# Attention stage of a hybrid block: narrow heads with tokens on the partitions, wide heads' probabilities as the stationary side

## The chip, the cores and the metric

The kernel runs on one core of one Trainium2 chip. The metric is the device time of one execution in microseconds (us). The core has TensorE (PE in the profile, with its weight loads as PEld), VectorE (DVE), ScalarE (ACT), GpSimd (POOL) and the DMA queues (SP issues most of them). Each engine works through its own list of instructions in order; they meet through semaphores.

## The reference

The input x holds 16 sequences of 256 tokens of 128 channels. Four layers follow each other, each as `x = x + layer(layernorm(x))`: attention (A), a routed feed-forward layer (B), a test-time-training layer (C) and the feed-forward layer again (D). Only A is changed here. It has 16 heads of 8 channels, its values are its keys, and each head sees a causal window of `max(4, 128 // 2**h)` keys:

```python
q, k = split(x @ Wqk + bqk); v = k
mask = (j <= i)[None] & (j > i - windows[:, None, None])
att = softmax(where(mask, q @ k.T / sqrt(8), -inf))
out = att @ v                                    # per head
gates = softmax(x @ Wgate + bgate)               # one gate per token and head
return (out * gates[..., None]).reshape(...) @ Wproj + bproj
```

Heads 0 to 4 have windows of 128, 64, 32, 16 and 8 keys and are called wide; the other eleven see four keys and are called narrow.

## The kernel before

Two sequences (512 tokens) are one pair, and eight pairs are worked through one after the other, each through A, B, C and D. Weights stay in SBUF. The order of work on every engine is written by hand: one function per stage and engine, with waits on counting semaphores. A pair's stage ends for the next one with `x_new`, which DVE's addition of the residual raises (L1326 in attention). The norm of the next pair's input is made under the end of D.

Attention before, in the order of the code:

- PE projects keys and queries of the wide heads, twice over for two halves of the partitions (L603, L604), and then keys and queries of all heads with the channels on the partitions (L605, L607). ACT copies them out of PSUM. POOL adds the projection's bias to x (L1530); it may do so only when the last pair's output has left, as both use the buffer `xb`.
- Wide heads, for each sequence b. `scores(b)`: masks and scores with queries on the partitions (L596, L626). `maxima(b)` on DVE takes the row maxima (L1235 to L1239). `lowered(b)` on PE: it transposes them (L650), DVE's `max_row(b)` subtracts them from the queries (L1245), and PE makes the scores again, lowered and with keys on the partitions (L596, L660, L665). ACT takes the exponentials in two parts (`wide_probs`, L998). `weighted(b)` multiplies the values, widened to 128 columns with a block of ones for the denominators, as the stationary side with the probabilities as the moving side (L687, L689).
- Narrow heads: channels on the partitions, tokens along the free side. POOL multiplies the queries by the keys shifted by 0 to 3 tokens (L1537); PE sums eight channels of a head and adds the mask (`shifted(b)`, L638, L642); DVE takes maxima and subtracts (`narrow_scores(b)`, L1251, L1252); ACT exponentials (L993); POOL multiplies by the shifted keys (L1543); DVE sums (`narrow_sums(b)`, L1258 to L1264) and divides (`narrow_finish(b)`, L1269, L1270).
- Gates: logits come with the wide heads' values by token (L697). DVE and ACT make the softmax, spread it to the channels, and PE transposes it (L713).
- End: DVE multiplies by the gates (L1276, after the wide heads' reciprocals L1286), PE projects (L720), DVE adds (L1326) and takes the next norm's statistics.

`keep_clock` issues matmuls whose result nobody reads (L551). `PS` is PSUM with its eight banks, `region` one SBUF buffer that holds the stages' tiles.

Of the kernel before, what the change touches and what calls it, by code (L numbers as in the profile page):

```python
# [8 lines left out]
P = 128  # L9
PAIRS = BATCHES // 2  # L10
# [14 lines left out]
NOT = -1e30  # L25
SCALE = float(np.float32(1.0 / math.sqrt(HD)))
# [10 lines left out]
def shape_constants():  # L37
# [24 lines left out]
    shift = np.zeros((1, NARROW, TOKENS), np.float32)  # L62
    for n in range(NARROW):
        shift[0, n, :NARROW - 1 - n] = NOT
    pick = np.zeros((P, 3, WIDE), np.float32)
    for g in (0, 64):
# [7 lines left out]
        "c_sum8": np.where(rows[:, None] // HD == rows[None, :] // HD, np.float32(SCALE), 0).astype(np.float32),  # L74
# [4 lines left out]
        "c_shift": shift.reshape(1, NARROW * TOKENS).astype(b16),  # L79
# [5 lines left out]
def hybrid_block(nc, t, out, layers="ABCD"):  # L85
# [9 lines left out]
    sum8 = sb("sum8", [P, P])  # L95
    band, bandT = sb("band", [P, QC], bf16), sb("bandT", [P, QC], bf16)
    onehot = sb("onehot", [3 * E, MT * P], bf16)
    shiftmask = sb("shiftmask", [1, NARROW * TOKENS], bf16)
    onesb = sb("onesb", [P, P], bf16)
    pick, pickb = sb("pick", [P, 3, WIDE]), sb("pickb", [P, WIDE])  # L100
    wqk, wgv, wproj = sb("wqk", [P, 2 * CH]), sb("wgv", [P, HEADS + WIDE * HD]), sb("wproj", [P, CH])
    wtwice, btwice, bq_wide = sb("wtwice", [P, 2, 2, 64]), sb("btwice", [P, 2]), sb("bq_wide", [P, 1])
    bqk = sb("bqk", [P, 2])
    bk_rep, bgate_rep, bproj_rep = sb("bk_rep", [P, WIDE * HD]), sb("bgate_rep", [P, HEADS]), sb("bproj_rep", [P, CH])
# [25 lines left out]
    pair_p, pair_w = sb("pair_p", [P, PT]), sb("pair_w", [P, PT])  # L130
# [12 lines left out]
    kpad = rg("A", 2 * (TOKENS + 4)).rearrange("p (b n) -> p b n", b=2)  # L143
    qT = rg("A", PT)
    q_wide, q_max = rg("A", PT), rg("A", PT)
    k_wide = rg("A", WIDE * PT).rearrange("p (h n) -> p h n", h=WIDE)
    prod = [rg("A", NARROW * TOKENS) for _ in range(2)]
    prob = prod
    wprob = [rg("A", NARROW * TOKENS) for _ in range(2)]
    rden = rg("A", PT)  # L150
    top = [rden[:, b * TOKENS:(b + 1) * TOKENS] for b in range(2)]
    at["F"] = at["A"]
    probT = rg("A", QC)
    probT_end = at["A"]
    VW = WIDE * (P + HD)
    v_wide = rg("A", 4 * VW).rearrange("p (n w) -> p n w", n=4)
    rowmax = rg("A", 4 * 64).rearrange("p (b n h) -> p b n h", b=2, n=2)
    num, den = rg("A", PT), rg("A", PT)
    gatedT = rg("A", PT)
    gl, ge = rg("A", CHUNKS * HEADS), rg("A", CHUNKS * HEADS)  # L160
    gm, gs = rg("A", CHUNKS), rg("A", CHUNKS)
    gexp = rg("A", CHUNKS * CH)
# [3 lines left out]
    tiles = [b[:, k * PT:(k + 1) * PT] for b in prod + wprob for k in range(2)] + [num, den, gatedT, gexp]  # L166
    hid, sg = tiles[0:BLOCKS], tiles[BLOCKS:BLOCKS + 3]
# [28 lines left out]
    def heads(ap):  # L196
# [22 lines left out]
    small = [(identb, t["c_identb"]), (sum8, t["c_sum8"]), (sum64, t["c_sum64"]),  # L219
             (band, t["c_band"]), (bandT, t["c_bandT"]), (onehot, t["c_onehot"]), (shiftmask, t["c_shift"]),  # L220
             (pick.rearrange("p a h -> p (a h)"), t["c_pick"]),
             (wqk, t["L0_attn_a_Wqk"]), (wgv[:, 0:HEADS], t["L0_attn_a_Wgate"]), (wproj, t["L0_attn_a_Wproj"]),
             (wgv[:, HEADS:HEADS + WIDE * HD], t["L0_attn_a_Wqk"][:, CH:CH + WIDE * HD]),
# [5 lines left out]
             (bqk[:, 0:1], t["L0_attn_a_bqk"][0:CH].unsqueeze(1)), (bqk[:, 1:2], t["L0_attn_a_bqk"][CH:2 * CH].unsqueeze(1)),  # L229
             (bk_rep, t["L0_attn_a_bqk"][CH:CH + WIDE * HD].partition_broadcast(P)),  # L230
# [218 lines left out]
    def key_presets(engine):  # L449

        engine.memset(kpad[:, :, 0:3], 0.0)
        return engine.memset(rowmax, 0.0)

    def value_presets(engine, step, count):

        engine.memset(v_wide, 0.0).then_inc(step, 1)
        engine.wait_ge(step, count)
        for h in range(WIDE):
            last = engine.memset(v_wide[:, :, h * P + 64 + h * HD:h * P + 64 + (h + 1) * HD], 1.0)
        return last  # L460

    first_presets, x_in, x_out = sem("first_presets"), sem("x_in"), sem("x_out")
    with nc.Block() as block:  # L463
        @block.vector
        def _(dve):
            key_presets(dve).then_inc(x_out, 1)
# [1171 lines left out]
```

## Time and profile before

| | |
|---|---|
| median of three runs | 1596.23 us (1591.12 to 1598.66) |
| profiled execution | 1594.21 us, its span 1592.2 us |
| busy share of the span | PE 90%, PEld 61%, DVE 73%, ACT 43%, POOL 28% |
| granted TensorE clock, mean | 0.976 |
| chain that ended last, by engine | PE 71%, DVE 18%, ACT 3%, POOL 2% |

The span is what the profiler saw of the program; the execution's own time is 2.0 us longer. A granted clock of 1.00 is 2.4 GHz and 0.50 is 1.2 GHz. Busy shares are means over the whole span. The chain goes back from the last instruction, at each step to whatever released it.

### The profile page before, as it was taken

How to read it: one execution, taken by the hardware profiler on the slowest of the kernel's cores; microseconds unless marked ns; L12 is line 12 of the kernel's file. 1: busy time of each engine (PE TensorE's matmuls, PEld its weight loads, DVE VectorE, ACT ScalarE, POOL GpSimd, SP SyncE). 2: the span in 40 equal slices, each digit the busy share in tenths (PEclk: the TensorE clock that was granted, in tenths of full speed). 3: DMA queues.
4: the chain of work that ended last, by engine and by line, in shares of the span. 5: the costliest groups of instructions: out<-in, count | busy, mean ns of one | idle time of the engine just before them, and what ended most of it. 6: DMA issues, size and time to landing. Idle time of an engine off the chain costs nothing.

```text
span 1592.2 us, 27089 instructions
## 1 busy us (share of the span) xinstructions
PE 1433.7 (90%) x10389; PEld 969.2 (61%) x10389; DVE 1166.8 (73%) x3100; ACT 689.3 (43%) x1255; POOL 441.3 (28%) x692
## 2 busy tenths in 40 slices
PE   3489989999899998899998998989989999899998
PEld 2256665666666666566665666666665666666665
DVE  2777876869767796767767787676866779666785
ACT  3234543345433553336543455334543355432652
POOL 2120442125230351304412044112422025130351
PEclk9699999999999999999999999999999999999999
DMA  7000000000000000000000000000000000000000
GB/s 202 7 1 1 2 8 7 1 1 2 8 8 1 1 2 7 7 1 1 2 14 1 1 1 8 8 1 1 1 8 8 1 1 2 8 7 1 2 2 7
DMA packets 21583, 13.95 MB, mean 9 GB/s; under 512 B 8352, under 2 KB 20304, under 8 KB 21456
## 3 DMA queue, kind: packets, MB, share of 16 engines
q1 hardware_dynamic: 17136, 7.30, 1.8%
q10 hardware_dynamic: 3808, 3.46, 0.7%
q8 instruction: 82, 1.34, 0.3%
q0 software_dynamic: 512, 1.48, 0.3%
q14 instruction: 45, 0.37, 0.1%
HBM read 10.13 MB, written 2.10 MB: 8 GB/s over the span
## 4 chain that ended last, share of the span: by engine, by line
PE 71%; DVE 18%; ACT 3%; POOL 2%; issue 2%; DMA 0%; SPq 0%; POOLq 0%; DVEq 0%
PE PS L752 10%; PE PS L589 9%; PE PS L831 7%; PE PS L591 6%; PE PS L590 6%; PE PS L826 6%; PE PS L882 4%; PE PS L551 3%; PE PS L861 2%; PE PS L743 2%; PE PS L871 2%; PE PS L810 2%; DVE region L1269 2%; POOL region L1543 2%; DVE region L1252 1%
## 5 line engine op out<-in xcount | busy, mean ns | idle before, releaser
L752 PE MATMUL PS<-wdT,region 128*128 128x128 f32 x1152 | 163.7, 286 | 18.9 <-DVE region L1412 9.9
L752 PEld LDWEIGHTS PS<-wdT,region 128*128 128x128 f32 x1152 | 138.7, 191 | 55.5 <-DVE region L1420 20.6
L1018 ACT ACTIVATE region<-PS 128x512 f32<-128x512 f32 x144 | 86.3, 599 | 146.8 <-PE PS L591 146.7
L831 PEld LDWEIGHTS PS<-Wst,region 128*64 128x64 f32 x1792 | 95.5, 136 | 84.9 <-issue 42.5
L1420 DVE TENSOR_TENSOR region<-region,PS 128x512 f32<-128x512 f32 x128 | 88.0, 687 | 63.2 <-PE PS L743 63.2
L831 PE MATMUL PS<-Wst,region 128*64 128x128 f32 x1792 | 122.6, 279 | 0.0
L1579 POOL TENSOR_TENSOR region<-region,s 128x512 f32<-128x512 f32 x64 | 66.8, 1044 | 196.7 <-DVE s L1487 196.7
L1054 ACT ACTIVATE region<-PS 128x512 f32<-128x512 f32 x128 | 76.5, 598 | 99.0 <-PE PS L831 98.9
L1412 DVE TENSOR_TENSOR region<-region,PS 128x512 f32<-128x512 f32 x144 | 98.0, 680 | 28.4 <-ACT region L1018 27.1
L1449 DVE TENSOR_REDUCE var<-region 128x8 f32<-128x512 f32 x128 | 86.9, 679 | 41.8 <-ACT region L1054 41.8
L826 PE MATMUL PS<-Est,sum 128*128 128x512 f32 x224 | 115.2, 596 | 0.0
L1048 ACT ACTIVATE Wst<-PS 64x512 f32<-64x512 f32 x128 | 75.9, 593 | 45.6 <-PE PS L861 42.8
L1589 POOL TENSOR_TENSOR Est<-Est,region 128x512 f32<-128x512 f32 x64 | 82.0, 1281 | 40.5 <-DVE region L1500 40.5
L882 PE MATMUL PS<-wo,outT 128*128 128x128 f32 x512 | 76.3, 296 | 11.7 <-ACT outT L1038 11.7
L1038 ACT ACTIVATE region<-PS 128x512 f32<-128x512 f32 x128 | 75.7, 598 | 25.7 <-PE PS L591 19.5
L551 PE MATMUL PS<-band,identb 128*128 128x512 bf16 x265 | 78.3, 443 | 7.5 <-PEq L463 7.5
L968 ACT ACTIVATE std<-mv,eps_ln 128x4 f32<-128x4 f32 (+1 forms) x24 | 7.2, 298 | 177.6 <-DVE mv L1170 177.6
L1569 POOL TENSOR_TENSOR x<-x,beo_rep 128x512 f32<-128x512 f32 x8 | 10.2, 1270 | 257.4 <-DVE xn L1178 257.4
L882 PEld LDWEIGHTS PS<-wo,outT 128*128 128x128 f32 x512 | 67.0, 204 | 18.7 <-ACT outT L1038 15.9
L1595 POOL TENSOR_TENSOR region<-x,xn 128x512 f32<-128x512 f32 x16 | 20.3, 1269 | 200.5 <-DVE xn L1178 200.5
L1530 POOL TENSOR_TENSOR region<-x,bproj_rep 128x512 f32<-128x512 f32 x8 | 10.1, 1265 | 218.8 <-DMA out<-region 214.9
L1543 POOL TENSOR_TENSOR region<-region 128x256 f32<-128x256 f32 x64 | 45.7, 744 | 84.8 <-ACT region L993 84.8
(310 smaller groups left out, 3592.7 us busy)
## 6 DMA issues: line engine op xcount, KB each, us to landing
x<-L_attn_a_x SPq DMA_DIRECT2D x16, 128.0 KB, 2.7
out<-region SPq DMA_DIRECT2D x16, 128.0 KB, 2.4
region<-L_attn_b_wq ACTq DMA_DIRECT2D x1, 512.0 KB, 5.1
region<-L_ffn_Wg SPq DMA_DIRECT2D x1, 512.0 KB, 6.3
region<-L_ffn_Wu SPq DMA_DIRECT2D x1, 512.0 KB, 15.6
region<-L_attn_b_wk ACTq DMA_DIRECT2D x1, 512.0 KB, 8.6
region<-L_ffn_Wd SPq DMA_DIRECT2D x1, 512.0 KB, 21.7
region<-L_attn_b_wv ACTq DMA_DIRECT2D x1, 512.0 KB, 11.4
```

The lines of the kernel that those rows point to most:

```text
L551: pe.matmul(PS[:, bank, :], identb, band[:, 0:512], start=True, stop=True)
L589: pe.matmul(o, lhs[:, 0], rhs[:, 0], start=start, stop=False)
L590: pe.matmul(o, lhs[:, 1], rhs[:, 0], start=False, stop=False)
L591: return pe.matmul(o, lhs[:, 0], rhs[:, 1], start=False, stop=True)
L752: last = pe.matmul(PS[:, 0, c * P:(c + 1) * P], hid[k][:, c * P:(c + 1) * P], wdT[:, order[k], :], start=(k == 0 and c == 0), stop=(k == B ...
L826: pe.matmul(o, sum64, Est[:, half(n)], start=True, stop=False, skip_group_check=True)
L831: last = pe.matmul(o[b * CHUNK:(b + 1) * CHUNK, h * P:(h + 1) * P], xT[:, hp, a:a + CHUNK], Wst[:, b, hp, :], start=False, stop=True, skip ...
L882: last = pe.matmul(o[:, 0:CH], outT[:, h, :], wo[:, h, :], start=(h == k and not first and n != LAST), stop=(h == k + 3 and n != LAST - 1))
L1018: act.activation(sg[k % 3], PS[:, 2 + k % 2, :], ACT.Silu).then_inc(S["sg_ready"], 1)
L1412: dve.tensor_tensor(hid[k], sg[k % 3], PS[:, 4 + k % 2, :], ALU.mult).then_inc(S["t_done"], 1)
L1420: dve.tensor_tensor(hid[k], hid[k], PS[:, 6 + k % 2, :], ALU.mult).then_inc(S["hid_ready"], 1)
L1449: dve.reduce_sum(col(dst, n), heads(src), AX.X).then_inc(S[ready], 1)
```

## The change

**Wide heads.** `weighted(b)` turns its sides: each 128x128 block of probabilities is now the stationary side, and the values (eight channels and a one for the denominator, 9 columns) move. The result has tokens on the partitions. Banks 5 and 6 hold it.

**Narrow heads.** A new buffer `xpad` holds the normed input with three zero columns ahead of each sequence. For each of the four blocks of 128 tokens `by_token(k)` on PE multiplies the input, shifted by 3, 2 and 1 tokens, with the narrow heads' key weights, and unshifted with `wtok`: keys, wide heads' values, gate logits and queries. So the shifted keys come out of the projection with tokens on the partitions (`token`). POOL adds the query bias and multiplies queries and keys, DVE sums eight channels (`narrow_scores(k)`), and maxima, exponentials, denominators and gates are then small tiles of 44 numbers a token block and partition. POOL multiplies the weights into the keys, DVE sums over the four shifts (`narrow_out(b)`). The value bias is a fifth term.

**End.** Gates are multiplied into the denominators' reciprocals; the finished head outputs are transposed by PE, copied by ACT and projected.

With it go `shifted`, `narrow_sums`, `narrow_finish`, `gated`, the two projections of all heads, the gates' transposes and the presets that POOL wrote in D.

```diff
-                pe.matmul(PS[:, 7, :], wqk[:, CH:2 * CH], xnT, start=True, stop=True).then_inc(S["k_ps"], 1)
-                pe.wait_ge(S["kw_ready"], at("kw_ready", 1))
-                pe.matmul(PS[:, 5, :], wqk[:, 0:CH], xnT, start=True, stop=True).then_inc(S["q_ps"], 1)
+                def by_token(k):
+
+                    if k == 1:
+                        pe.wait_ge(S["kw_ready"], at("kw_ready", 1))
+                    if k >= 2:
+                        pe.wait_ge(S["tok_ready"], at("tok_ready", k - 1))
+                    o = PS[:, 7 - k % 2 * 2, :]
+                    a = k % 2 * P
+                    for n in range(NARROW - 1):
+                        pe.matmul(o[:, n * NC:(n + 1) * NC], xpad[:, k // 2, a + n:a + n + P], wtok[:, 0:NC], start=True, stop=True)
+                    a += NARROW - 1
+                    pe.matmul(o[:, KEYS - NC:TOK], xpad[:, k // 2, a:a + P], wtok, start=True, stop=True).then_inc(S["tok_ps"], 1)
...
                 def weighted(b):
...
-                        pe.matmul(o, v_wide[:, 2 * b, h * P:(h + 1) * P], probT[:, old:old + TOKENS],
-                                  start=(h == 0), stop=(h == WIDE - 1), skip_group_check=True)
...
+                    def old(h, k):
+                        a = (512 + h * TOKENS if h < 4 else 3 * 512 + P) + k * P
+                        return pe.matmul(o[:, k, h, :], probT[:, a:a + P], values[:, 2 * b, h, :], start=h == 0, stop=k == 0,
+                                         skip_group_check=True)
...
+                by_token(0)
                 scores(0)
-                shifted(0)
+                by_token(1)
+                by_token(2)
                 lowered(0)
-                pe.wait_ge(S["shift_free"], at("shift_free", 1))
-                shifted(1)
-                pe.wait_ge(S["probT_ready"], at("probT_ready", 2))
+                by_token(3)
                 scores(1)
                 pe.wait_ge(S["v_ready"], at("v_ready", 1))
+                pe.wait_ge(S["tok_ready"], at("tok_ready", 4))
                 weighted(0)
                 lowered(1)
...
                 weighted(1)
-                keep_clock(0, 5)
+                pe.wait_ge(S["narrow_out"], at("narrow_out", 2))
+                out_transposed(0, 0)
+                out_transposed(1, 0)
+                keep_clock(0, 3)
...
+                by_token(1)
+                by_token(2)
                 wide_probs(0)
+                by_token(3)
+                act.wait_ge(S["gate_arg"], at("gate_arg", 1))
+                act.activation(gn, gl, ACT.Exp).then_inc(S["gate_exp"], 1)
+                act.wait_ge(S["narrow_arg"], at("narrow_arg", 1))
+                act.activation(score, score, ACT.Exp, scale=SCALE).then_inc(S["narrow_exp"], 1)
                 wide_probs(1)
...
+                narrow_scores(0)
                 maxima(0)
                 max_row(0)
...
+                narrow_scores(1)
+                narrow_scores(2)
+                gates()
                 maxima(1)
+                scored = mark(narrow_scores(3))
+                narrow_maxima(scored)
                 max_row(1)
+                wide_finish(0, slice(0, 2), 1)
+                narrow_weights()
+                narrow_out(0)
+                narrow_out(1)
+                wide_finish(1, slice(0, 1), 2)
+                wide_finish(1, slice(1, 2), 3)
...
+                for k in range(4):
+                    pool.wait_ge(S["tok_ready"], at("tok_ready", k + 1))
+                    link(pool.tensor_tensor(token[:, k, TOK - NC:TOK], token[:, k, TOK - NC:TOK], bq_rep, ALU.add))
+                    pool.tensor_tensor(qk[:, k].rearrange("p (n w) -> p n w", n=NARROW),
...
+                pool.wait_ge(S["narrow_ready"], at("narrow_ready", 1))
                 for b in range(2):
...
+                    part = slice(2 * b, 2 * b + 2)
+                    pool.tensor_tensor(weights[:, part, 0:KEYS].rearrange("p t (m d) -> p t m d", d=HD),
```

In the rows of the order that follow, a line number is that of the kernel they are taken from; what stands in brackets is the semaphore waited for.

DVE at the start of a pair's attention, before: the wide keys (L1226), the maxima, `max_row(0)` and the gates.

```order
L1226 TENSOR_SCALAR region<-PS,pick,pickb 128x256 [waits kw_ps,presets]
L1226 TENSOR_SCALAR region<-PS,pick,pickb 128x256 x4
L1235 TENSOR_REDUCE region<-PS 128x4 [waits s_ps]
L1239 TENSOR_REDUCE region<-PS 128x1
L1245 TENSOR_TENSOR region<-region,PS 128x256 [waits maxT_ps]
```

The same place after; L1255 is `narrow_scores`, L1240 to L1244 the maxima, L1250 `max_row(0)`.

```order
L1233 TENSOR_SCALAR region<-PS,pick,pickb 128x256 [waits kw_ps]
L1233 TENSOR_SCALAR region<-PS,pick,pickb 128x256 x4
L1255 TENSOR_REDUCE region<-region 128x44 [waits qk_ready]
L1240 TENSOR_REDUCE rowmax<-PS 128x4 [waits s_ps]
L1244 TENSOR_REDUCE rowmax<-PS 128x1
L1250 TENSOR_TENSOR region<-region,PS 128x256 [waits maxT_ps]
L1255 TENSOR_REDUCE region<-region 128x44 [waits qk_ready] x2
```

One sum, which waits for POOL's first product, has moved ahead of the maxima.

PE between `scores(1)` and `lowered(1)`, before: the end of the scores (L626), the value products, the first transpose of the maxima.

```order
L626 MATMUL PS<-region 128x256
L687 MATMUL PS<-region 128x256 [waits probT_ready,v_ready,shift_w]
L689 MATMUL PS<-region 128x128
L687 MATMUL PS<-region 128x256 [waits probT_ready]
L650 MATMUL PS<-ident,rowmax 64x128 [waits max_ready]
```

The same place after; L632 is the end of the scores, L682 and L687 the value products, L645 the transpose.

```order
L632 MATMUL PS<-region 128x256
L682 MATMUL PS<-values,region 128x9 [waits probT_ready,tok_ready,v_ready]
L682 MATMUL PS<-values,region 128x9
L687 MATMUL PS<-values,region 128x9
L682 MATMUL PS<-values,region 128x9 x2
L682 MATMUL PS<-values,region 128x9 [waits probT_ready]
L645 MATMUL PS<-ident,rowmax 64x128 [waits max_ready]
```

Ten matmuls of 128 and 256 columns have become fifteen of 9 columns.

DVE after `max_row(1)`, before: sums of the narrow heads, then reciprocals and products.

```order
L1245 TENSOR_TENSOR region<-region,PS 128x256 [waits maxT_ps]
L1258 TENSOR_TENSOR pair_p<-region 128x512 [waits prob_ready]
L1260 TENSOR_TENSOR pair_w<-region 128x512 [waits prod_ready]
L1269 RECIPROCAL region<-region 128x256 [waits n_sums]
L1269 RECIPROCAL region<-region 128x256 [waits wide_copied,dve_step]
L1286 RECIPROCAL region<-PS 40x128 [waits pv_ps]
```

The same place after: the narrow heads' maxima ahead of `max_row(1)` (L1276 to L1278), then `wide_finish(0)` (from L1300), `narrow_weights` (L1284 to L1287) and `narrow_out` (L1292).

```order
L1276 TENSOR_TENSOR region<-region,edge 3x2x44 [waits dve_step]
L1278 TENSOR_TENSOR region<-region 128x176 [waits dve_step]
L1250 TENSOR_TENSOR region<-region,PS 128x256 [waits maxT_ps]
L1300 RECIPROCAL region<-PS 128x10 [waits pv_ps]
L1284 TENSOR_REDUCE region<-region 128x44 [waits gate_ready,narrow_exp]
L1287 TENSOR_TENSOR region<-region 128x176 [waits dve_step]
L1292 TENSOR_REDUCE region<-region 128x2x88 [waits weights_ready] x2
```

The reciprocals are of 5 to 44 numbers a partition in place of 128 and 256, and `max_row(1)` has three small operations of the narrow heads ahead of it.

## Rows read from the trace of the kernel before

**Rows 1.** The page's first lines: span; busy us, share, instructions by engine.

```profile
span 1592.2 us, 27089 instructions
PE 1433.7 (90%) x10389; PEld 969.2 (61%) x10389; DVE 1166.8 (73%) x3100; ACT 689.3 (43%) x1255; POOL 441.3 (28%) x692
```

**Rows 2.** Timeline, pair four: attention's first and last instruction (start us, us, engine line).

```profile
638.64 1.09 PE L603 MATMUL PS<-xnT,wtwice 128*128 128x256 f32 x4
...
676.87 0.42 DVE L1326 TENSOR_TENSOR x<-region,PS 128x256 f32<-128x256 f32 x1 [0.37 <-PE PS L720]
```

**Rows 3.** Chain of waits, 638 to 684 us: shares by line, then pieces (start, us).

```profile
by line: PE PS L551 10.2%; DVE region L1269 7.7%; POOL region L1543 6.8%; POOL region L1537 5.7%; DMA out<-region 5.5%; DVE region L1252 5.3%; DVE region L1251 5.0%; PE PS L638 4.7%; DVE region L1286 4.2%; issue 3.0%; DVE pair_w L1260 2.8%;
...
652.54 1.24 DVE region L1252
...
654.94 3.12 POOL region L1543 x4
...
667.47 1.76 DVE region L1269
...
672.41 0.97 DVE region L1286
...
676.83 4.06 PE PS L551 x13
```

**Rows 4.** Timeline, attention of pair four and the router behind it.

```profile
642.81 0.98 PE L596 MATMUL PS<-band,identb 128*128 128x512 bf16 x5
...
642.90 1.26 POOL L1530 TENSOR_TENSOR region<-x,bproj_rep 128x512 f32<-128x512 f32 x1 [30.83 <-DMA out<-region]
...
645.63 1.10 PE L697 MATMUL PS<-wgv,xnT 128*128 128x56 f32 x8
645.76 0.69 DVE L1235 TENSOR_REDUCE region<-PS 128x4 f32<-128x512 f32 x1 [3.96 <-PE PS L626]
...
647.76 0.42 DVE L1239 TENSOR_REDUCE region<-PS 128x1 f32<-128x256 f32 x1
...
649.17 0.66 PE L650 MATMUL PS<-ident,region 128*64 128x128 f32 x8
...
651.88 0.81 PE L665 MATMUL PS<-region 64*128 64x256 f32 x5
...
659.47 0.70 PE L687 MATMUL PS<-region 128*128 128x256 f32 x2
...
664.22 0.66 PE L650 MATMUL PS<-ident,region 128*64 128x128 f32 x8 [1.21 <-DVE region L1239]
...
666.93 1.83 ACT L998 ACTIVATE region<-PS 128x1024 f32<-128x1024 f32 x2 [3.05 <-PE PS L660]
...
682.45 0.97 PEld L727 LDWEIGHTS PS<-gateT,xnT 128*128 128x128 f32 x8 [0.53 <-ACT xnT L971]
```

**Rows 5.** Stretches: PE, PEld, DVE, ACT, POOL busy us (x); granted clock.

```profile
672.60:674.60 2.00, 0.60 (x5) 0.52 (x4) 1.90 (x4) 0.00 (x0) 0.00 (x0) 1.00 0.00 0
674.60:676.60 2.00, 1.08 (x6) 0.87 (x5) 1.79 (x6) 0.00 (x0) 0.00 (x0) 0.80 0.00 0
676.60:678.60 2.00, 2.00 (x7) 0.76 (x5) 1.30 (x8) 0.33 (x2) 0.00 (x0) 0.50 0.00 0
```

**Rows 6.** Groups of instructions, whole run: busy us, mean ns of one.

```profile
L1484 DVE TENSOR_REDUCE s<-region 128x8 f32<-128x512 f32 x64 | 43.9, 686 | 2.2
L1569 POOL TENSOR_TENSOR x<-x,beo_rep 128x512 f32<-128x512 f32 x8 | 10.2, 1270 | 257.4 <-DVE xn L1178 257.4
L1579 POOL TENSOR_TENSOR region<-region,s 128x512 f32<-128x512 f32 x64 | 66.8, 1044 | 196.7 <-DVE s L1487 196.7
L1576 POOL TENSOR_TENSOR ra<-rs,eta 128x8 f32<-128x8 f32 x64 | 13.1, 204 | 37.0 <-DVE rs L1474 36.2
L603 PE MATMUL PS<-xnT,wtwice 128*128 128x256 f32 x32 | 8.7, 395 | 0.0
L604 PE MATMUL PS<-xnT,wtwice 128*128 128x512 f32 x16 | 8.2, 592 | 0.0
```

More of the change, by code:

```diff
@@ L447, in hybrid_block @@
     xout = out.rearrange("(i b) (c n) d -> i b n c d", b=2, n=CHUNK)
[L449 to L462, printed above, removed]
+    x_in, x_out = sem("x_in"), sem("x_out")
     with nc.Block() as block:
-        @block.vector
-        def _(dve):
-            key_presets(dve).then_inc(x_out, 1)
         @block.gpsimd
         def _(pool):
-            value_presets(pool, first_presets, 1)
+            pool.memset(xpad[:, :, 0:NARROW - 1], 0.0)
+            pool.memset(rowmax, 0.0)
+            pool.memset(values, 1.0)
         @block.sync
@@ new lines, in weighted @@
+                    pe.wait_ge(S["probT_ready"], at("probT_ready", 2 * b + 1))
+                    for h in range(2):
+                        old(h, 0)
+                        old(h, 1)
+                        own(h)
+                    pe.wait_ge(S["probT_ready"], at("probT_ready", 2 * b + 2))
+                    for h in range(2, WIDE):
+                        last = old(h, 0)
+                    if b:
+                        last.then_inc(S["pv_ps"], 1)
+                    for h in range(2, WIDE):
+                        old(h, 1)
+                        last = own(h)
@@ L691, in weighted, with out_transposed @@
                     last.then_inc(S["pv_ps"], 1)
+                def out_transposed(k, b):
+                    return pe.transpose(PS[:, 7 - 3 * k, b * P:(b + 1) * P], heads_out[:, 2 * b + k, :], ident)
+                by_token(0)
                 scores(0)
-                pe.wait_ge(S["k_ready"], at("k_ready", 1))
-                for n in range(CHUNKS):
-                    a = n * (HEADS + WIDE * HD)
-                    last = pe.matmul(PS[:, 7, a:a + HEADS + WIDE * HD], xnT[:, n * P:(n + 1) * P], wgv, start=True, stop=True)
@@ L717, in attention @@
+                out_transposed(0, 0)
+                out_transposed(1, 0)
+                keep_clock(0, 3)
                 for k in range(2):
[L718 removed]
+                    pe.wait_ge(S["heads_ready"], at("heads_ready", 2 + k))
+                    out_transposed(k, 1).then_inc(S["outT_ps"], 1)
+                for k in range(2):
+                    pe.wait_ge(S["outT_ready"], at("outT_ready", 1 + k))
                     for c in (2 * k, 2 * k + 1):
[L720 removed]
+                        last = pe.matmul(PS[:, 3 - k, c * P:(c + 1) * P], heads_outT[:, c * P:(c + 1) * P], wproj, start=True, stop=True)
@@ L1319, in attention @@
-                for k in range(2):
-                    wide_finish((2 * k, 2 * k + 1))
-                    gated(1, (2 * k, 2 * k + 1))
+                wide_finish(0, slice(0, 2), 1)
[4 more added lines that the diff above has]
+                wide_finish(1, slice(1, 2), 3)
                 for k in range(2):
```

322 lines of the change are left out of this document (140 added, 182 removed).

## Prediction

> **What bounds the kernel now.** I read the page first: PE is busy 90% of the span [rows 1], but that is an average over four stages in each of eight pairs, and only the first, the attention, is changed. So I took the fourth pair's attention from the timeline: from its first matmul at 638.64 to the end of the addition that hands on the new x, at 677.29 [rows 2], 38.65 us. Everything later in the pair waits for that addition, and the next pair's attention for this pair's end; so what the stage loses comes off the total eight times. Then the chain of waits through it [rows 3]. The reader is to see that it is no PE chain. Its first 5 us wait for the old output to leave (POOL's addition L1530 starts at 642.90, when that DMA lands); then it runs through POOL products, DVE maxima, subtractions and sums of the narrow heads (L1537, L1251, L1252, L1543, L1258), and at the end through DVE reciprocals (L1269, L1286: 1.76 and 0.97 us a piece), with PE idle between bursts. By the shares in the first row of [rows 3] the lines that the change deletes there (L1269, L1543, L1537, L1252, L1251, L638, L1286, L1258) hold 42% of 46 us, 19.4 us. They are not simply won: other work takes their place.
>
> **The change part by part, as one new chain for this pair.** Prices first. DVE: 512 elements 0.686 [rows 6], 1024 elements 1.24 (L1252) [rows 3], so about 0.15 us and 1.05 ns an element; a reciprocal 1.76 for 256 (L1269), some 6 ns an element. POOL: 8 elements 0.204, 512 elements 1.270 with two full operands and 1.044 with one operand spread over the inner elements [rows 6], so 0.19 us and 2.1 or 1.7 ns an element. PE: a fp32 matmul is two instructions; 256 more columns cost 0.197 us each (L604 against L603) [rows 6], and where there are few columns the weight loads pace them: eight with 16 columns have their loads in 0.97 us, so one each (0.97 - 0.19) / 7 = 0.111 us (L727) [rows 4].
>
> 1. Start. Two whole projections (L605, L607) go, four token products come, each six small instructions at 0.111 and two of 232 columns at 0.193: 1.06 us. The first scores are ready about 644.4 instead of 645.7, but this is worth nothing: DVE now has a sum ahead of the maxima that waits for POOL, and behind that wait stand maxima and max_row, and behind them PE's lowered(0). POOL's first product can't start before L1530 ends, 644.17 (1.26 us after 642.90) [rows 4]. Addition of 88 (0.37), product of 352 (0.93, or 0.77 by the cheaper row), a link: 645.55. DVE sum of 352 (0.52): 646.1. Maxima as now 2.42 (645.76 to 648.18) [rows 4]: 648.5.
> 2. lowered(0) starts there; now it starts at 649.17, because PE first did shifted(0), which goes. Here 0.6 us are won. It takes 3.5 as before (649.17 to 652.69) [rows 4]: 652.0.
> 3. Now PE waits for L1252 and does shifted(1) before it turns to scores(1). After: token product 1.06, scores 2.82 (642.81 to 645.63) [rows 4]: 655.9, against 659.47 now (L687) [rows 4]. POOL has the three other products done by then; they cost nothing as long as ACT's copies come early (each some 0.6). The fourth copy stands behind both exponentials on ACT and feeds the gates, whose values PE waits for; they are due at about 655.0, 0.9 us ahead of need.
> 4. Value products: 15 matmuls of 9 columns, 30 instructions at 0.111, 3.33 us; now the same work takes about 3.3. PE gains nothing: it loads 30 blocks of weights instead of streaming columns. 659.25.
> 5. lowered(1): maxima(1) end at 658.5, so PE waits no more for them (now L650 waits until 664.22). On DVE the narrow heads' sum, mask, maximum and subtraction (0.52, 0.2, 0.33, 0.33) stand ahead of max_row(1), which ends at 660.4, while PE still lays masks: no cost, with 0.4 us to spare. PE done at 662.7; the first exponential starts 2.71 after the start (664.22 to 666.93) [rows 4] and takes 0.95: 662.95. Second value products 3.33: 666.3.
> 6. Beside it the narrow path: wide_finish(0) 0.65, four small DVE operations 1.35, two POOL products of 704 elements (1.36 to 1.68 each), the last DVE sum of 880 (1.07). From 660.4 this ends at 666.3 to 666.9. I take 666.6, so both paths meet, and 0.3 us is PE's new wait for narrow_out.
> 7. Tail: two transposes and three clock matmuls, two small finishes (1.25), transpose, ACT copy (0.4), projection, addition, statistics, addition: 3.8 us, 670.4. The reciprocals of 256 and 128 columns, gate transposes and gated products go.
>
> Gain at full clock: 677.3 - 670.4 = 6.9 us a pair, 55 us in all. Setup and the other stages I count at nothing: the removed presets lie on POOL under the FFN, and at the start DVE waits for x.
>
> **The clock is the unknown price.** In the tail now PE is busy 0.60 and 1.08 of 2 us, and the granted clock falls from 2.4 to 1.2 GHz, 0.80 and then 0.50 of full [rows 5]. There it costs little: behind it stand 13 clock matmuls of 512 columns, which take 4.06 us instead of 13 x 512 / 2.4 GHz = 2.77, 1.3 lost, partly under the norm. The value products will look busy, yet 9 columns are 9 x 0.77 = 7 ns of array work in each 111. They stand twice in the pair, and lowered(1), which must not be slow, lies between. No row shows whether such work holds the clock. Bounds: nothing, or lowered(1), the second products and the tail at half speed (3.5 + 3.3 + 0.65 + 0.4 + 1.5 = 9.4 us). I take two falls a pair, each costing 1.7, half of a lowered(): nearest to the 1.3 of that row. Net 6.9 - 3.4 = 3.5 us a pair, 28 us: 1594.2 (the profiled execution) becomes 1566; the median of the runs is 2.0 above it, so 1568.
>
> The Trainium skill (TensorE: Matmul & The Clock Gate, Part 4: PE-mode transpose) says that transposes do not lift the clock as ordinary matmuls do, so that not all that a trace counts as busy holds it; no run here shows that yet. By the rows' busy time alone the forecast would be that of rival B, by this rule it is the one above.
>
> **Rivals.**
> B. The clock holds, or its falls hit only stretches where PE waits for DVE. For: PE counts as busy from 649 to 654 and again to 667 in the new chain. Against: the fall in [rows 5] came behind two rows in which PE was busy 1.7 of 4 us. 1596.2 - 55 = 1541.
> C. Slower: the low clock lasts from the first value products to the end of the clock matmuls in every pair. 9.4 - 6.9 = 2.5 us lost a pair: 1616. It decides from a loss of 6.9 on. Against it: lowered(1) is dense work and should bring the clock back before the second products.
> D. POOL's products with three- and four-dimensional patterns cost twice what plain rows show. Then the first one delays maxima(0) by 1.3, the last two the end by 3.4 (narrow_out, not PE, is last), and 1 us of the clock's loss shows besides: 6.9 - 5.7 = 1.2 a pair: 1587. For: no row has such a pattern; L1579 with its spread operand speaks against.
>
> **How the numbers follow.** Forecast 0.50, with its own range 1552 to 1582 (a loss by the clock of 1.7 to 5.2 us); B 0.22; C 0.08; D 0.20. The range runs from B's 1541 to 1594, where D with more clock loss ends. About 0.5% (8 us) is what a measurement tells from no change: faster takes the forecast, B and two fifths of D, 0.80; the same 0.12, the rest of D; slower 0.08, C.
>
> **What would show it.** Step 1: POOL's 88-addition right behind L1530, DVE's first sum ahead of the maxima ending near 646. Step 4: thirty loads at 0.11, or 0.22 if the clock is low. Steps 5 and 6: PE's wait for narrow_out under 1 us, the last sum at about 28 us from the stage's start. The stage as a whole 32 us at full clock, 35 as forecast. The rows of granted clock decide between forecast, B and C; POOL's mean for 704 elements decides D. I am wrong if the clock stays up through the stage, or if other stages move.

## The result, and the profile after

The changed kernel takes 1552.4 us (median; 1549.4 to 1552.9), the kernel before beside it 1595.8 (1591.1 to 1598.7): ratio 0.9727, 95% interval 0.9701 to 0.9754. The forecast was 1568 in a range of 1541 to 1594, and faster. So the direction and the range held, but the sum did not come out the way it was written: the attention gave less than forecast, and stages that I had put at nothing gave the rest.

I cut the two profiled executions at the same places (first matmul of the attention, end of the second L1326, first router matmul, first matmul of the next stage) and added up over the eight pairs, in us:

| stretch | before | after | change |
|---|---|---|---|
| start of the program to the first attention matmul | 72.0 | 68.9 | -3.1 |
| attention | 306.5 | 287.4 | -19.1 |
| norm behind the attention | 40.9 | 32.8 | -8.2 |
| first feed-forward layer and the norm behind it | 265.0 | 265.0 | 0.0 |
| TTT layer and the norm behind it | 669.2 | 665.1 | -4.1 |
| second feed-forward layer to the next pair | 238.6 | 231.7 | -6.9 |

The parts make up the 41.4 us between the spans, 1592.2 [rows 1] and 1550.8. Here are the page's first lines of the changed kernel.

```profile
span 1550.8 us, 27308 instructions
...
PE 1427.9 (92%) x10597; PEld 1002.0 (65%) x10597; DVE 1103.3 (71%) x3058; ACT 681.1 (44%) x1263; POOL 398.6 (26%) x585
```

PE is busy for a larger share of a shorter span, DVE and POOL have lost the reciprocals, products and presets. Now the timeline of pair four's attention in the changed kernel (it starts at 621.96), the rows that answer to the numbered steps.

```profile
621.96 1.09 PE L593 MATMUL PS<-xpad,wtwice 128*128 128x256 f32 x4
...
626.18 1.26 POOL L1538 TENSOR_TENSOR region<-x,bproj_rep 128x512 f32<-128x512 f32 x1 [32.82 <-DMA out<-region]
...
627.40 0.37 POOL L1543 TENSOR_TENSOR region<-region,bq_rep 128x88 f32<-128x88 f32 x1
...
628.81 0.52 DVE L1255 TENSOR_REDUCE region<-region 128x44 f32<-128x352 f32 x1 [3.70 <-POOL region L1544]
...
631.71 0.66 PE L645 MATMUL PS<-ident,rowmax 128*64 128x128 f32 x8 [1.69 <-DVE rowmax L1244]
...
632.30 1.00 PE L585 MATMUL PS<-bandT,identb 128*128 128x128 bf16 x10
...
637.66 0.99 POOL L1544 TENSOR_TENSOR region<-region 128x352 f32<-128x352 f32 x1
637.79 1.05 DVE L1264 TENSOR_TENSOR values<-region,bk_rep 128x160 f32<-128x160 f32 x1
...
639.14 0.61 PE L682 MATMUL PS<-values,region 128*128 128x9 f32 x4
...
643.18 1.78 PE L585 MATMUL PS<-bandT,identb 128*128 128x128 bf16 x10
...
645.84 2.78 POOL L1554 TENSOR_TENSOR region<-region 128x704 f32<-128x704 f32 x2 [5.52 <-DVE region L1287]
...
647.28 3.80 DVE L1292 TENSOR_REDUCE region<-region 128x176 f32<-128x880 f32 x2 [1.52 <-POOL region L1554]
...
652.69 0.67 PE L707 MATMUL PS<-ident,region 128*128 128x128 f32 x2
...
657.03 2.97 PE L540 MATMUL PS<-band,identb 128*128 128x512 bf16 x13
657.44 0.40 DVE L1326 TENSOR_TENSOR x<-region,PS 128x256 f32<-128x256 f32 x1
```

The reader is to see four things. POOL's 88-addition stands right behind L1538 and DVE's first sum behind POOL, with PE waiting 1.69 us behind the maxima, as step 1 said. The ten mask matmuls of lowered(1) take 1.78 us at 643.18; the same ten in lowered(0), at 632.30, took 1.00. The two last sums take 3.80 us, not twice 1.07. And PE reaches L707 at 652.69, 1.6 us after the last sum has ended (651.08), so PE is last here, not the narrow path. The clock says why; these are stretches of the same pair (columns: the stretch's length, then busy us and count of PE, PEld, DVE, ACT, POOL, then the granted clock, DMA share, GB/s).

```profile
638.00:640.00 2.00, 2.00 (x16) 1.27 (x12) 1.93 (x6) 0.16 (x1) 1.13 (x2) 1.00 0.00 0
640.00:642.00 2.00, 2.00 (x20) 2.00 (x19) 2.00 (x6) 0.00 (x0) 0.32 (x1) 1.00 0.00 0
642.00:644.00 2.00, 2.00 (x20) 1.69 (x21) 1.86 (x7) 0.35 (x1) 0.00 (x0) 0.80 0.00 0
644.00:646.00 2.00, 2.00 (x14) 1.56 (x13) 1.63 (x6) 0.00 (x0) 0.16 (x1) 0.50 0.00 0
...
648.00:650.00 2.00, 1.93 (x18) 1.96 (x18) 2.00 (x2) 0.74 (x1) 0.62 (x1) 1.00 0.03 8
650.00:652.00 2.00, 2.00 (x11) 2.00 (x12) 1.54 (x4) 0.00 (x0) 0.00 (x0) 0.51 0.00 0
```

In the first two rows, which hold the first value products from 639.14 on, PE counts as busy for the whole 2 us; then the clock falls to half, from 2.4 to 1.2 GHz. In the second burst, which starts at 648.08, it falls again, not behind the burst but in its middle. Two falls in this pair are what the forecast had taken. In pair four of the kernel before it fell once in the attention, in the tail [rows 5].

### The profile page after: what moved, and what is told of

It reads as the page before. It is cut to its first block, busy times and chain, and to the rows that moved or that the text cites. A ratio compares the mean times of both kernels' runs of the same rounds, so it can differ in the third digit from the quotient of the medians.

```text
span 1550.8 us, 27308 instructions
## 1 busy us (share of the span) xinstructions
PE 1427.9 (92%) x10597; PEld 1002.0 (65%) x10597; DVE 1103.3 (71%) x3058; ACT 681.1 (44%) x1263; POOL 398.6 (26%) x585
## 4 chain that ended last, share of the span: by engine, by line
PE 80%; DVE 8%; ACT 3%; issue 1%; DMA 1%; POOL 1%; SPq 0%; POOLq 0%
PE PS L763 10%; PE PS L578 9%; PE PS L842 7%; PE PS L580 7%; PE PS L579 6%; PE PS L837 6%; PE PS L893 4%; PE PS L540 3%; PE PS L872 3%; PE PS L682 2%; PE PS L882 2%; PE PS L754 2%; PE PS L821 2%; PE PS L585 2%; PE PS L660 1%
## 5 line engine op out<-in xcount | busy, mean ns | idle before, releaser
L540 PE MATMUL PS<-band,identb 128*128 128x512 bf16 x249 | 70.1, 423 | 6.4 <-PEq L454 6.4
L1538 POOL TENSOR_TENSOR region<-x,bproj_rep 128x512 f32<-128x512 f32 x8 | 10.1, 1262 | 236.0 <-DMA out<-region 229.8
L578 PE MATMUL PS<-xnT,wgT 128*128 128x512 f32 x144 | 66.2, 460 | 2.7
L1588 POOL TENSOR_TENSOR region<-region,ra 128x512 f32<-128x512 f32 x64 | 66.7, 1042 | 5.0
```

The source lines that it names most:

```text
L540: pe.matmul(PS[:, bank, :], identb, band[:, 0:512], start=True, stop=True)
L578: pe.matmul(o, lhs[:, 0], rhs[:, 0], start=start, stop=False)
```

## The experiments

Each kernel was timed against the kernel before, in three rounds. Stage times are those of the profiled execution, cut as in the table above. The wide value products come first, since the rest is read against them.

**Wide value products.** Only the moving side grows; per head the nine wanted columns lie at 99 h, the other columns of the block are the neighbours' and are not read.

```diff
-    matmul(o[:, k, h, :], probT[:, a:a + P], values[:, 2 * b, h, :], ...)        # 9 columns
+    matmul(o[:, k, h, :], probT[:, a:a + P], wide[:, 2 * b:2 * b + 2, :], ...)   # 90 columns
```

> The changed kernel, but each value product streams 90 columns (the values of all five heads of two blocks of tokens) instead of 9 and only the 9 that belong to the head are read afterwards; the number of weight loads, of instructions and all waits stay. The clock theory: the granted clock falls because the value products stream almost nothing, and what it takes from the attention is half-speed work in lowered(1), the second products and the tail. Then the falls behind the value products go; the attention takes 33.0 to 33.8 us a pair instead of 35.9 (the narrow path, whose last sum ends 29.1 us from the stage's start, becomes the bound), the norm behind it stays at 3.8, and the time is 1531 to 1538. Rival (the narrow path, POOL's products and DVE's two sums of 1.95 us, already sets the stage's length, and the low clock only fills waits): no change, 1549 to 1556. Second rival (ten times the columns cost PE time, since 90 columns take longer than a weight load): thirty products at 0.14 or more, 2 x 0.9 us a pair slower where the clock did not matter, 1566.

1530.0 us, ratio 0.9606 (0.9592 to 0.9620), just below the 1531 to 1538 of the clock theory: the theory holds, and the first rival falls. The attention takes 32.92 us in pair four instead of 35.89, the norm behind it 3.81. The stretches of the wide kernel that answer to those above (its pair four starts 1.8 us earlier):

```profile
636.00:638.00 2.00, 2.00 (x16) 1.22 (x13) 1.93 (x6) 0.26 (x1) 1.14 (x2) 1.00 0.00 0
638.00:640.00 2.00, 2.00 (x21) 2.00 (x20) 2.00 (x6) 0.00 (x0) 0.51 (x1) 1.00 0.00 0
640.00:642.00 2.00, 2.00 (x25) 1.71 (x24) 1.87 (x6) 0.35 (x1) 0.00 (x0) 1.00 0.00 0
642.00:644.00 2.00, 2.00 (x25) 1.78 (x22) 1.83 (x7) 0.45 (x1) 0.00 (x0) 1.00 0.00 0
```

PE's busy time and the weight loads read the same to a few hundredths in the first two rows; the clock of the next two is 1.00 instead of 0.80 and 0.50. The second rival falls too: the first thirty value instructions run from 637.33 until lowered(1) starts at 640.84, 3.51 us, against 3.45 with nine columns (639.14 to 642.59). And with the clock held the narrow path is last, as expected of it:

```profile
649.38 0.44 PE L708 MATMUL PS<-ident,region 128*128 128x128 f32 x2 [1.11 <-DVE region L1293]
```

**Maxima first.**

```diff
-    narrow_scores(0); maxima(0); max_row(0)
+    maxima(0); narrow_scores(0); max_row(0)
```

> The changed kernel, but DVE takes maxima(0) ahead of the sum narrow_scores(0), which now stands between maxima(0) and max_row(0). The theory of step 1 (the maxima, and behind them PE's lowered(0), wait for POOL's first product and so for the old output's DMA): in pair four the maxima begin at about 5.8 us from the stage's start instead of 7.3, PE's wait of 1.69 us ahead of lowered(0) shrinks to about 0.2, and the stage is 1.3 to 1.6 us shorter in each pair, 1540 to 1542; more, to 1536, if the fall of the clock that three pairs show at 11 us goes with the wait. Rival (something else ends last, the narrow path through POOL or the exponentials): lowered(0) is earlier, the end of the stage is not, 1550 to 1555.

1548.5 us, ratio 0.9720 (0.9695 to 0.9744), which cannot be told from the changed kernel's 0.9727. Here my expectation missed and the rival did not hold either. PE's wait ahead of lowered(0) is down to 0.20 us and the eight attentions are 7.6 us shorter (279.8), but the norms are 1.8 and the TTT layers 5.2 us longer, at a mean granted clock of 0.950 instead of 0.960. The 7.6 are not the step of 1.5 us a pair that I had expected. In pair four the value products start 15.70 us after the stage's start instead of 17.18, and still end at 30.89, where they ended at 30.88: the low clock behind the first products lasts about twice as long, by the granted clock of the 2 us stretches, and takes the step back. The gain is that of pairs three and eight (33.1 and 32.9 us instead of 37.9 and 37.8), less 2.9 in pair one. The profiled execution is the slowest of this kernel's four (1543.8 to 1551.7), so its stages show the poorer end of them.

**Presets back.** One memset, into a buffer that nobody reads, behind POOL's addition in the last feed-forward layer.

```diff
+    else:
+        pool.memset(spare, 0.0)      # 128 x 2720
```

> The changed kernel with one more POOL instruction in the last feed-forward stage of each pair: a memset of 128 x 2720 into a buffer that nobody reads, at the place where the kernel before had its memset of v_wide. The theory (this memset stretched DVE's TENSOR_SCALAR in the routing, 0.93 instead of 0.20 us, and with it the start of the stage, and its removal is what I counted at nothing): the instruction is back at about 0.9 us, the stage is 0.8 to 1.0 us longer in each pair, 1558.5 to 1561. Rival (the stage is shorter because of where the attention's work left the clock or the queues): TENSOR_SCALAR stays at 0.20, 1550 to 1555.

1559.3 us, ratio 0.9783 (0.9763 to 0.9803), above the changed kernel's interval; the last feed-forward layers take 236.9 us instead of 231.7, 0.65 a pair where I had expected 0.8 to 1.0. The timelines of the three kernels there, before, after, and with the memset back:

```profile
609.29 2.37 POOL L456 MEMSET region<- 128x2720 f32 x1
...
610.78 0.93 DVE L1340 TENSOR_SCALAR region<-region 128x64 f32<-128x64 f32 x1 [0.59 <-ACT region L1013]
```

```profile
594.85 0.20 DVE L1340 TENSOR_SCALAR region<-region 128x64 f32<-128x64 f32 x1 [0.88 <-ACT region L1022]
```

```profile
598.36 2.36 POOL L1606 MEMSET spare<- 128x2720 f32 x1
599.90 0.87 DVE L1341 TENSOR_SCALAR region<-region 128x64 f32<-128x64 f32 x1 [0.88 <-ACT region L1023]
```

This addition of a constant to 64 elements takes 0.20 us alone. Beside the memset it ends at 611.71 and 600.77, 0.05 us after the memset (611.66 and 600.72): it waits for POOL to finish. The page SBUF — State Buffer of the Trainium skill (Who interferes with whom) calls the ports that VectorE and GpSimd share an exclusive lock, held for a whole instruction; these rows agree. Of the 6.9 us by which the layer got shorter, this one memset explains 5.2. The other 1.7 are presets too: in the kernel before two shorter memsets (0.10 and 0.31 us) stand ahead of the long one, so that it ends 0.3 us later in most pairs. Summed over the eight pairs the addition takes 8.48 us in the kernel before, 6.75 with the one memset and 1.60 without, steps of 1.7 and 5.2.

**The kernel before, with its clock held in the tail.**

```diff
-    keep_clock(0, 5)
+    keep_clock(0, 11)
     for k in range(2):
+        if k:
+            keep_clock(0, 3)
```

> The kernel before, with eleven clock matmuls instead of five ahead of the two projections at the attention's end and three more between them; nothing else. The clock theory of the norm behind the attention (5.1 us in the kernel before and 3.8 in the changed one, because in the kernel before the clock falls in the last 1.5 us of the attention and the thirteen clock matmuls of the norm run at half speed, while in the changed kernel the fall comes earlier and is over by then): the norm takes 3.8 to 4.0, seven pairs gain 1.1 to 1.7 us, 1584 to 1588. Rival (the norm is shorter in the changed kernel because of less work on DVE or ACT around it): norm still near 5.1, 1594 to 1600.

1578.0 us, ratio 0.9910 (0.9895 to 0.9925), more than expected. The norms take 31.3 us instead of 40.9, 3.91 in every pair; the attention wins 1.9 and the TTT layer 2.3. The norm's clock matmuls, which took 4.06 us [rows 3], in this kernel and then the stretches of its tail:

```profile
673.07 2.97 PE L551 MATMUL PS<-band,identb 128*128 128x512 bf16 x13
```

```profile
672.00:674.00 2.00, 1.73 (x11) 1.00 (x10) 1.90 (x8) 0.00 (x0) 0.00 (x0) 1.00 0.00 0
674.00:676.00 2.00, 2.00 (x12) 0.98 (x11) 1.57 (x11) 1.33 (x2) 0.00 (x0) 1.00 0.00 0
```

So all but 0.8 of the 8.2 us that the norm won by the change are the clock's: with the clock held it takes 3.91 us in the kernel before and 3.81 in the changed one. The old kernel dropped the clock just ahead of the norm; the new one drops it earlier and in five pairs of eight has it back by then (2.97 us for the same thirteen matmuls in the row of the changed kernel above), while in the other three the norm still takes 4.5 to 4.7.

**The last sum as three additions**, in the changed kernel and in the wide one.

```diff
-    dve.reduce_sum(heads_out, weights "p t (n w) -> p t w n", X)
+    dve.tensor_tensor(w[0:176], w[0:176], w[176:352], ALU.add)        # 352 elements
+    dve.tensor_tensor(w[0:88], w[0:88], w[88:176], ALU.add)           # 176
+    dve.tensor_tensor(heads_out, w[0:88], w[352:440], ALU.add)        # 176
```

> The changed kernel with its narrow values unchanged; only DVE's last sum over five terms (880 elements read in strides of 88, 1.95 us each) becomes three additions of rows that lie together (352, 176 and 176 elements, 0.52, 0.33 and 0.33 by the rows of before, 1.2 to 1.5 with the links). The theory (in the changed kernel PE ends last: in pair four the last sum ends at 651.08 and PE comes to the transposes behind it at 652.69, since half of its second products run at the low clock): the narrow path is 1 to 1.5 us shorter and the time is unchanged, 1549 to 1555. Rival (the narrow path ends the stage): 1.0 to 1.5 us a pair, 1540 to 1545. A third possibility, that additions on DVE that lie beside POOL's products are stretched as the addition of the value bias was (1.05 us instead of 0.32), would show as additions of 1 us and more, and no gain either.

> The kernel with the wide value products (90 columns instead of 9, the attention 32.93 us where the clock holds, 1530.0) and the last sum as three additions. The theory: with the clock held PE ends its second products at 648.3 of its pair four and waits 1.11 us for the second sum; that wait goes nearly whole, 0.9 to 1.1 us a pair, 1521 to 1524. If the additions are stretched beside POOL's second product to three times their length, the first sum takes 3 us or more and the gain is nothing or a loss, 1529 to 1540.

1558.9 us, ratio 0.9789 (0.9753 to 0.9825), and 1532.7, ratio 0.9649 (0.9616 to 0.9682): no gain in either. In the first the attentions are even 5.4 us longer at a mean clock of 0.952. In the second the third possibility holds for the first of the two sums:

```profile
642.41 2.77 POOL L1558 TENSOR_TENSOR region<-region 128x704 f32<-128x704 f32 x2 [5.59 <-DVE region L1288]
643.85 1.71 DVE L1294 TENSOR_TENSOR region<-region 128x352 f32<-128x352 f32 x1 [1.52 <-POOL region L1558]
...
646.23 0.52 DVE L1294 TENSOR_TENSOR region<-region 128x352 f32<-128x352 f32 x1
```

The addition takes 0.52 us alone and 1.71 beside POOL's second product; it ends 0.38 us behind that product's end (645.18). What the second sum wins the first one loses. In the unfavourable pairs of the second kernel the clock fell in the attention as well (34.4 us against 32.8), so that its time says less than its rows.

**Wide products and maxima first; and all four edits,** the fourth being the value bias in two additions, which takes L1264 out of the gates' chain.

```diff
+    value_bias(0)                      # tokens of the first half, ahead of gates()
     gates(); maxima(1); ...; max_row(1)
+    value_bias(1)                      # tokens of the second half
```

> The kernel with the wide value products and with maxima(0) ahead of the first narrow sum. On the changed kernel alone the maxima first gave 1548.5 instead of 1552.4: its stage shrank by about 1 us but the norm behind it and the TTT stage grew, by low clock. The theory: with the clock held nothing gives the gain back; lowered(0) starts 1.3 to 1.5 us earlier, the falls that two pairs of the wide kernel still show at PE's wait ahead of lowered(0) go, and the time falls from 1530 to 1516 to 1520. Rival (the end of the stage does not hang on lowered(0), the small gain was all): 1525 to 1528.

> Wide value products, maxima first, the last sum as three additions, and the value bias added in two parts, tokens of the first half ahead of the gates and of the second half behind max_row(1), so that no addition of 1.05 us stands between the gates' subtraction and their softmax. The theory adds the parts: 1516 to 1520 from the first two, 8 less from the additions (if they are not stretched by POOL), 2 to 4 less from the value bias: 1504 to 1511. If the additions are stretched: 1515 to 1525. If the time stays at 1516 to 1520 with short additions, PE's own work, not the narrow path, ends the stage.

1525.0 us, ratio 0.9593 (0.9578 to 0.9607), and 1525.1, ratio 0.9596 (0.9580 to 0.9613). The first lands in the rival's range (1525 to 1528) and not in the theory's (1516 to 1520), though the rival's reason does not hold: the end of the stage did follow lowered(0), as the attention fell from 32.92 to 31.46 us in pair four, 12.2 us over the eight. But the TTT layers went from 665.8 to 670.7 and the start of the program from 70.2 to 72.2. The second is a miss: additions and value bias bring nothing, the attention stays at 31.45. Its value products start 15.71 us after the stage's start, in a kernel without the split value bias 15.70: the 1.05 us of L1264 had lain beside PE's scores.

**The sum's terms side by side,** on top of wide products and maxima first.

```diff
-    weights "p (t w)";   2 POOL products of 704;  DVE sum over "p t (n w) -> p t w n"
+    weights "p (t w n)"; 4 POOL products of 352, written in strides of 5;  DVE sum over the last axis
```

> Wide value products and maxima first (1525.0, the attention 31.46 us where the clock holds), and the five terms of the narrow heads' last sum lie side by side: POOL writes its products in strides of five elements, in four instructions of 352 instead of two of 704, and DVE's sum of 880 reads them in order. Two theories of the 1.95 us of that sum, which I had put at 1.07. The first (reading in strides of 88 elements costs it, since the second sum, which no POOL product lies beside, takes as long as the first): the sum falls to 1.0 to 1.15 us, in both places; POOL's products cost 0.93 to 1.0 each if its strided writes are free, 3.8 in all instead of 2.8, and the transposes behind the second sum start about as now or 0.3 earlier: 1521 to 1526, faster only if POOL loses less than the sum wins. The second (a sum of 880 simply costs 1.95 after one of 352 costs 0.52): the sum stays and the stage is 1 us longer, 1532.

1512.0 us, ratio 0.9495 (0.9463 to 0.9527), better than either theory's time, by the first one's mechanism. The expectation had overlooked that a sum of 1.95 us is longer than a product of 1.41, so that both sums stood one behind the other in the path. The groups, in the changed kernel (the kernel with wide products and maxima first has 1944 ns for the sum) and with this edit:

```profile
L1292 DVE TENSOR_REDUCE region<-region 128x176 f32<-128x880 f32 x16 | 30.4, 1948 | 12.2 <-POOL region L1554 12.2
...
L1554 POOL TENSOR_TENSOR region<-region 128x704 f32<-128x704 f32 x16 | 22.2, 1409 | 46.7 <-DVE region L1287 46.7
```

```profile
L1555 POOL TENSOR_TENSOR region<-region 128x352 f32<-128x352 f32 x32 | 24.8, 833 | 44.7 <-DVE region L1288 44.7
L1293 DVE TENSOR_REDUCE region<-region 128x176 f32<-128x880 f32 x16 | 17.1, 1070 | 17.1 <-POOL region L1555 17.1
```

The same 880 elements take 1.07 us when they lie in order and 1.95 in strides of 88. The attention goes to 30.41 us, about 1.06 less in each undisturbed pair; POOL's four products with strided writes take 0.3 us a pair more than the two before (24.8 against 22.2 over the run). Of the 11.5 us between the two profiled spans (1523.2 without this edit, 1511.7 with it) the attentions hold 8.8 and the TTT layers 2.0, where four pairs instead of six show the clock's fall; that the edit brought this is not shown.

**Clock matmuls at the end of the TTT layer, and both edits,** again on top of wide products and maxima first.

```diff
     query_states(n - 1)
+    keep_clock(4, 8)
     transposes(...)
```

> Wide value products and maxima first, and eight clock matmuls on PE at the end of the TTT stage, behind the last query states and ahead of the transposes, where PE waits 1.88 us for DVE in the profile of that kernel and the granted clock falls in six of eight pairs. The clock theory (what the shorter attention won came back as half-speed work at the end of the TTT stage, 84.1 us instead of 82.6): the fall goes, the stage takes 82.6 in every pair, 9 to 11 us less, 1514 to 1516. Rival (the longer TTT stage is something else, or the matmuls delay the transposes): 1525 or more.

> Both of the edits of the two runs before, on the kernel with wide value products and maxima first. If they do not touch each other, the differences add: 1510 to 1516. If the clock's falls only move to another stage when one is filled, the sum of the two is not reached.

1512.0 us, ratio 0.9500 (0.9473 to 0.9527), and 1505.4, ratio 0.9455 (0.9433 to 0.9478). The stretches at the end of pair five's TTT layer, without the clock matmuls and with them:

```profile
937.00:939.00 2.00, 0.57 (x5) 0.46 (x5) 1.74 (x6) 0.49 (x2) 0.00 (x0) 0.99 0.00 0
939.00:941.00 2.00, 2.00 (x12) 2.00 (x11) 0.69 (x1) 0.00 (x0) 0.00 (x0) 0.50 0.03 8
```

```profile
930.00:932.00 2.00, 1.95 (x12) 0.99 (x11) 1.90 (x7) 0.30 (x1) 0.00 (x0) 1.00 0.00 0
932.00:934.00 2.00, 1.74 (x16) 1.50 (x14) 0.53 (x1) 0.22 (x1) 0.00 (x0) 1.00 0.00 0
```

With the wait filled the layer takes 82.6 us in all eight pairs, so its longer pairs were the clock's. 1505.4 lies below the 1510 to 1516 expected, because each edit alone had won more than expected; but in time the two do not add. Each took 13.0 us from 1525.0, which would make 1499. In the profiled spans 4.5 us are missing from the sum of the two: 2.1 in the TTT layers (660.6 with both, 660.5 with the clock matmuls alone), 1.7 at the start of the program and 0.7 in the attentions (243.9). 1505.4 is the best version, 88 us below the kernel before beside it (1593.2), where the changed kernel is 43 below its own (1595.8).

## Why the prediction was right, and where it was not

1. *Start, lowered(0), scores(1), the first value products (steps 1 to 4).* Counted from the stage's start, with the forecast in brackets: DVE's first sum ends at 7.4 us (7.5), the maxima at 9.7 (9.9), PE ends lowered(0) at 13.3 (13.4) and starts the value products at 17.2 (17.3), which take 3.45 (3.33). The chain was read rightly. One price in it was wrong without effect: L1264, 0.32 us by the price of its 160 elements, took 1.05 beside POOL's product, in the way of the additions of the experiments above; the spare 0.9 us shrank to 0.3.
2. *The second products and the end of PE's path (step 5).* 27.7 us by the sum at full clock; 30.7 in the changed kernel, 28.1 in the wide one. The step is right at full clock, and the difference is the clock's.
3. *The narrow path (step 6).* The term that was mis-sized: "the last DVE sum of 880 (1.07)" measured 1.95. I had priced it from a sum and a subtraction that read in order and did not ask how this one reads. The run with the terms side by side shows 1.07 to the hundredth. An overlap went with it: the sum over the first sequence, which at 1.07 would have been hidden beside POOL's second product of 1.41, was not, so both sums count. POOL's products, at 1.41, lay within the 1.36 to 1.68 given, so rival D is out. The path ends at 29.1 instead of 28.0.
4. *Tail (step 7).* 3.8 forecast; 3.7 in the wide kernel, 5.15 in the changed one, mostly at half clock.
5. *The gain at full clock.* 6.9 us forecast; the wide kernel shows 38.65 - 32.92 = 5.7. The missing 1.2 is the sum's: 1.06 come back when it reads in order.
6. *The clock.* Two falls a pair, 3.4 us forecast; pair four shows two, and 35.89 - 32.92 = 3.0. They cost more than that, 2.6 us on PE's path and 1.4 in the tail, but 1.1 of it stands in place of the wait for the narrow path that the wide kernel shows. Rival B (the clock holds) and rival C (low throughout) are out. Over the eight pairs it is not even: the attention takes 33.1 us in pair one and 37.8 or 37.9 in pairs three and eight, where PE's wait of 1.69 us ahead of lowered(0) stands ahead of a third fall; the kernel with the maxima first has that wait no more, and in these two pairs no fall at that place. The same wait stands in pairs two and four to seven without one; what decides between them is not shown. So the attentions won 19.1 us, 2.4 a pair, not 28.
7. *"Setup and the other stages I count at nothing."* This step failed, by 22 us. I charged the new falls and did not credit the old one, whose price stood in [rows 3] (4.06 us instead of 2.77): the norms won 8.2, and the run on the kernel before shows that all but 0.8 are the clock. I hid the presets "under the FFN" and asked only whether POOL had room, not whether DVE beside it was slowed: the 6.9 us of that layer are this, 5.2 by the run that puts one memset back and 1.7 by the rows of the others. The other two stages are not shown to be the change's doing. The TTT layer's 4.1 us are pairs in which the clock falls at its end or does not, and filling PE's wait there ends them; there are four long pairs before and three after, and three to six in the other kernels without that filling, with no order by the length of the attention. The start's 3.1 us are the weights' arrival: PE's first transpose follows the DMA of L_ffn_Ws_d, at 26.07 us in the profiled execution of before and 22.87 of after, but 25.43 in the run that only adds clock matmuls to the kernel before, and 25.31, 22.96 and 25.19 in three runs with the changed kernel's loads.

So 1552 lies between the forecast and rival B, and not for B's reason. An attention that fell short by 9 us and 22 us elsewhere that I had not looked for make the 13 us between the forecast for the profiled execution (1566) and its time (1552.6). That the time stayed so close is in part luck: the two errors run against each other. The forecast's own range does not hold it when it is worked out from one base: 1596.2 less eight times 5.2 is 1554.6, and the 1552 in the text came from the profiled 1594.2. And by the prediction's own last test it was wrong in one point: other stages did move, by more than the attention.

One reading is to be set right without effect on the sum: the 42% of the chain's shares come out with L1260, which stands in that row at 2.8%, and not with L1258.

## What to carry to other kernels

Price the clock on both sides of a change: the falls that it brings, and those of the old kernel that it ends or moves; and when a step inside a stage gets shorter and the stage or the total does not, look for half-speed rows behind it. Where an instruction is taken off an engine that seemed hidden, look at what ran beside it on the other engine. Price a sum by the order in which it reads, not by its count of elements alone; here side-by-side terms brought it from 1.95 us to 1.07.

## What the runs showed of the hardware

- PE busy for the whole of a stretch, with the weight loads busy for most of it, did not hold the clock: 2.00 of 2 us busy, and 0.80 and 0.50 granted in the rows behind. The same instructions with 90 columns took the same time and kept it at 1.00. The rule weighed in the prediction, that not all that a trace counts as busy holds the clock (the Trainium skill, TensorE: Matmul & The Clock Gate, Part 4: PE-mode transpose), is stated there of transposes; no run here tests transposes, but for these value products it came out so.
- On DVE an addition of two operands, and one with constants, waited for the end of POOL's running instruction: 0.52 became 1.71, 0.20 became 0.93. The sum of one operand did not: 1.95 or 1.07 us, beside POOL's product and without it.
- DVE's sum over five terms 352 bytes apart took 1.95 us, in order 1.07. The page SBUF — State Buffer of the Trainium skill (Door 1: The DMA port swizzle) says that each access which crosses to a new line of 16 bytes pays a penalty; DVE's rows agree in direction. It is not so for every stride: the kernel before has a DVE maximum over four terms 1024 bytes apart in PSUM, and its 1024 elements take 1.22 us (the row below), what the prediction's price for reading in order gives (0.15 and 1.05 ns an element). POOL's writes in steps of 20 bytes paid little: the product of the value bias and the gates, 352 elements, takes 0.80 us with its writes in order and 0.83 in these steps.

```profile
L1251 DVE TENSOR_REDUCE region<-PS 128x256 f32<-128x1024 f32 x16 | 19.5, 1218 | 0.0
```
